# Front in plain f32 and value weights on row halves, in a fused attention and expert kernel

## What was changed

- Transfers: the first key and query weights and the norm vectors come in one transfer ("head") instead of three; the value weights in two halves; the late experts' weights are fetched later.
- Queries and weighed queries of all pairs are single plain f32 products. The four products of a weighing (keys of context and of tokens, for two heads of 64 rows) alternate between the two row halves of TensorE. No high and low parts of queries, query weights and key weights are made.
- Value products alternate between row halves; half of them come before the transposes, and their later steps are cut into halves between maxima.
- Maxima of the first 1024 columns come first for all four parts of the queries, so the last two blocks of transposes come between the maxima.
- Work moves: folds from ScalarE to VectorE (t1), to GpSimd (t2k) and from GpSimd to ScalarE (t2); five row tiles are normalised by GpSimd and one by VectorE, where VectorE had six; two of four row groups are split in the loop.

```diff
-MAXW = COLS // 4 // 2 * 2
-MAXR = -(-(SC - 3 * MAXW) // 2) * 2
+EARLY_COLS = 1024
+LATE_MAX = -(-(COLS - EARLY_COLS) // 4) * 2
+MAX_COLS = [(0, EARLY_COLS // 2), (EARLY_COLS // 2, EARLY_COLS), (EARLY_COLS, EARLY_COLS + LATE_MAX), (COLS - LATE_MAX, COLS)]
-DVE_ROWS = [range(LATS + 3, LATS + FULL // 2), range(LATS + FULL // 2, KT - 4)]
+DVE_ROWS = range(LATS + 3, LATS + 4)
+POOL_ROWS = [range(LATS + 4, LATS + FULL // 2), range(LATS + FULL // 2, KT - 4)]
-BUSY = (10, 8, 6, 7)
+BUSY = (9, 2, 4, 2)
+TURN_LATE_AT = 7
+VALUE_PRODUCTS_AFTER = {4: range(0, 2), 5: range(2, 4)}
+VALUE_HALVES = range(8, 14)
+PADDED = range(1, 5)
+ROWS_LOW = {1: 2, 2: 7, 3: 9}
+ROWS_HIGH = {2: 4, 3: 5}
...
-            act.dma_start(vec_t[:, :], a["vec_t"]).then_inc(vec_in, 16)
-
-            act.dma_start(wk_t[:, 0:P], a["wk_t"][:, 0:P]).then_inc(first_wk_in, 16)
-            act.dma_start(wq_raw[:, 0:P], a["wq_t"][:, 0:P]).then_inc(first_wq_in, 16)
+            act.dma_start(head[:, :], a["head"]).then_inc(head_in, 16)
...
-            def queries_high(p):
+            def queries_out(p):
                 i, n = TURNS.turn(("q", p))
                 dve.wait_ge(filled[i], n)
+                nc.vector.tensor_copy(q[:], misc[:, i, 0:SX]).then_inc(emptied[i], 1)
...
-                use(("q", p), lambda m: split_product(m[:, 0:SX], wq_hi[:, w], wq_lo[:, w], lat_hi[:], lat_lo[:]))
+                use(("q", p), lambda m: mm(m[:, 0:SX], weights, lat_t[:], start=True, stop=True))
...
-            def weigh(p, s):
+            def weigh(p):
...
+                for s in range(2):
...
+                    for h, (i, n) in enumerate(banks):
+                        ins = mm(misc[:, i, SX * s:SX * s + SX], wk[s][HEAD[h], p, :], q[HEAD[h], :], start=True, stop=True)
...
+                for n in quarters:
+                    for o in range(2):
+                        ins = mm(value_bank(2 * g + o)[:, n * P:n * P + P], wv[HEAD[o], 4 * g + n, :], wo_t[HEAD[o], 4 * g + n, :], start=True, stop=True)
...
+            value_products(0, range(4))
             pe.wait_ge(token_rows, 1)
             pe.wait_ge(dve_rows, 1)
             pe.wait_ge(act_rows, 1)
             turn_rows(0)
+            pe.wait_ge(pool_rows, 1)
             turn_rows(1)
...
             for _, _, j in FIRST_MAX:
+                if j == TURN_LATE_AT:
...
+                    turn_rows(2)
+                    turn_rows(3)
+                if j % 4 == 0:
+
+                    pe.wait_ge(cols_high, j // 4 + 1)
+                maxima(0, j, j in PADDED)
+                if j in VALUE_PRODUCTS_AFTER:
+                    value_products(1, VALUE_PRODUCTS_AFTER[j])
+                if j in VALUE_HALVES:
+                    value_weights(VALUE_PARTS + VALUE_HALVES.index(j) // 2, VALUE_HALVES.index(j) % 2)
```

More of the change, by code:

```diff
@@ L199, in build @@
         router_t = sb("router_t", [P, E])
-        vec_t = sb("vec_t", [P, 5])
+        head = sb("head", [P, 2 * P + 5])
+        first_wk, first_wq, vec_t = (head[:, lo:hi] for lo, hi in ((0, P), (P, 2 * P), (2 * P, 2 * P + 5)))
         lat_w = sb("lat_w", [P, 1])
@@ L273, in build @@
         rest_got = sem("rest_got")
-        vec_in = sem("vec_in")
-        first_wk_in = sem("first_wk_in")
-        first_wq_in = sem("first_wq_in")
+        head_in = sem("head_in")
         wk_in = sem("wk_in")
         wq_in = sem("wq_in")
-        value_in = sem("value_in")
+        value_in = [sem(f"value_in{i}") for i in range(2)]
         router_in = sem("router_in")
@@ L374, in value_bank @@
         def value_bank(j):
-            return (o_ps[:, 1, :], score[:, SBANKS - 1, :])[j % 2 if j < 2 * VALUE_PARTS else 0]
+            if j == 0:
+                return score[:, SBANKS - 1, :]
+            return (score[:, 1, :], o_ps[:, 1, :])[j % 2 if j < 2 * VALUE_PARTS else 1]
         block = ctx.enter_context(nc.Block())
@@ L417, in _ @@
                                     pattern=[[-1, P]], channel_multiplier=1)
-            nc.gpsimd.memset(wk[0][0][:, :, 0:1].bitcast(F32), 0.0)
-            nc.gpsimd.memset(wk[0][1][:, :, 0:1].bitcast(F32), 0.0).then_inc(consts_done, 1)
+            nc.gpsimd.memset(wk[0][:, :, 0:1], 0.0).then_inc(consts_done, 1)
+            for e in range(E):
+                nc.gpsimd.memset(expert_no[:, :, e], float(e))
+            nc.gpsimd.memset(weight[:], 0.0)
+            nc.gpsimd.memset(inverse_e[:], float(np.exp(-1.0)))
             link = [0]
@@ L447, in _ @@
                 nc.gpsimd.tensor_tensor(shrunk[:, lo:hi], shrunk[:, lo:hi], rstd[:, lo:hi], ALU.mult).then_inc(rstd_done, 1)
[L448 to L461, removed]
+                for k in POOL_ROWS[h]:
+                    ins = nc.gpsimd.tensor_scalar(rows_in[:, k, 1:D], rows_in[:, k, 1:D], mean[:, k:k + 1], rstd[:, k:k + 1],
+                                                  ALU.subtract, ALU.mult)
+                ins.then_inc(pool_rows, 1)
             pool.sem_inc(lows_done, R32)
-            pool.wait_ge(others_wq_high, 1)
-            nc.gpsimd.tensor_tensor(wq_lo[:, P:], wq_raw[:, P:], wq_hi[:, P:].bitcast(F32), ALU.subtract).then_inc(wq_split, 1)
             for j in range(COL_CHUNKS):
@@ L472, in _, with rows_low @@
                 nc.gpsimd.tensor_tensor(cols_lo[:, c], cols_in[:, c], cols_hi[:, c].bitcast(F32), ALU.subtract).then_inc(cols_split, 1)
-            for g, (lo, hi) in enumerate(GROUPS):
+            def rows_low(g):
+                lo, hi = GROUPS[g]
                 pool.wait_ge(high_set, g + 1)
@@ L496, in _ @@
                                             ALU.subtract).then_inc(lows_done, 1)
+                for g in range(1, len(GROUPS)):
+                    if n == ROWS_LOW[g]:
+                        rows_low(g)
                 at = ((n - LEAD) // KT, (n - LEAD) % KT)
@@ L546, in value_weights_out, with keys_out @@
                 nc.scalar.activation(dst, value_bank(j).rearrange("p (t d) -> p t d", d=D), ACT.Copy).then_inc(value_copied, 1)
-            def keys_high(s, c):
+            def keys_out(s, c):
                 lo, hi = KEY_PAIRS[c]
                 first = 1 - s
[L552 to L555, removed]
-            def queries_high(p):
-                take(("q", p), lambda m: [(q_hi[rows, SX * h:SX * h + SX], m[HEAD[h], 0:SX]) for h in range(2) for rows in HEAD], q_hi_done)
+                take(("wk", s, c), lambda m: [(wk[s][:, lo:hi, first:D], m[:, 0:(hi - lo) * D].rearrange("p (t d) -> p t d", d=D)[:, :, first:D])])
             def weighed_high(p):
-                for s in range(2):
-                    take(("g", p, s), lambda m: [(g_hi[p % 2][:, s, :], m)], g_hi_done)
+                for h in range(2):
+                    take(("g", p, h), lambda m: [(g_hi[p % 2][:, :, SX * h:SX * h + SX], m.rearrange("p (s n) -> p s n", s=2))], g_hi_done)
             def exps(n):
@@ L626, in _ @@
             act.wait_ge(filled[i], n)
[L627 to L634, removed]
+            nc.scalar.activation(lat_t[:], misc[:, i, 0:SX], ACT.Identity, scale=q_affine[:, 0:1], bias=q_affine[:, 1:2]).then_inc(emptied[i], 1)
@@ L635, in _ @@
+            take(("q", 0), lambda m: [(q[:], m[:, 0:SX])])
+            keys_out(1, 0)
             act.wait_ge(rstd_done, 2)
             normalise(0)
-            queries_high(0)
+            weighed_high(0)
+            for j in range(2):
+                cols_high_copy(j)
+            for j in range(2):
+                value_weights_out(j)
+            for j in range(2):
+                cols_copy(j)
             act.wait_ge(rstd_done, 3)
             normalise(1)
[L640 to L657, removed]
+            value_weights_out(2)
@@ L658, in _ @@
+            for j in range(2, COL_CHUNKS):
+                cols_high_copy(j)
+            value_weights_out(3)
+            for j in range(2, COL_CHUNKS):
+                cols_copy(j)
+            value_weights_out(4)
+            rows_high(0)
+            value_weights_out(5)
+            fold(t2, lat_w[:], lat_b[:], t2_done)
+            value_weights_out(6)
+            rows_high(1)
             for n in range(LEAD):
                 exps(n)
+            value_weights_out(7)
             for p in range(PAIRS):
@@ L668, in _ @@
                         split_high(SPLIT_AT.index((p, k)))
+                    for g in (2, 3):
+                        if (p, k) == (0, ROWS_HIGH[g]):
+                            rows_high(g)
                     if k == 0 and p >= 1:
@@ L751, in row_stats, with normalise, fold @@
                 chain(ins)
-            def normalise(h):
-                for k in DVE_ROWS[h]:
-                    r = rows_of(k)
-                    ins = nc.vector.tensor_scalar(rows_in[0:r, k, 1:D], rows_in[0:r, k, 1:D], mean[0:r, k:k + 1], rstd[0:r, k:k + 1],
+            def normalise():
+                for k in DVE_ROWS:
+                    ins = nc.vector.tensor_scalar(rows_in[:, k, 1:D], rows_in[:, k, 1:D], mean[:, k:k + 1], rstd[:, k:k + 1],
                                                   ALU.subtract, ALU.mult)
```

(73 more changed lines are left out.)

205 lines of the change are left out of this document (92 added, 113 removed).

## What the kernel has to compute

```python
lat = layer_norm(x_norm, ln2) * (1 + scale) + shift      # 256 tokens
kv_in = concat(layer_norm(ctx, ln1), lat)                # 1601 + 256 rows of 128
q = lat @ Wq.T;  k, v = split(kv_in @ Wkv.T)             # 16 heads of 64
w = softmax(q k^T / 8);  out = (w v) @ Wo.T;  x = x + out
x = x + shared_expert(norm(x)) + top2_of_16_experts(norm(x))
```

## The kernel as it stood

| | |
|---|---|
| time, median of 3 | 299.72 us (298.72 to 299.96) |
| the profiled execution's own time | 300.99 us |
| its span | 299.2 us (cores 295.7 to 299.2) |
| PE busy | 283.1 us, 95% |
| DVE, ACT, POOL busy | 195.9, 194.2, 203.6 us |
| share of the chain that ended last | PE 82%, DVE 6%, ACT 3%, DMA 3% |

### Its profile

The page is one execution under the profiler, slowest core; times in us unless marked ns, Lnnn a source line. Parts: engine busy times, 40 slices in busy tenths (PEclk is TensorE's granted clock), DMA queues, the critical chain, the costliest instruction groups (busy, mean ns, idle before and its releaser), DMA issues.

```text
span 299.2 us, 4472 instructions; the slowest of 8 cores (295.7 to 299.2 us)
## 1 busy us (share of the span) xinstructions
PE 283.1 (95%) x1467; PEld 231.8 (77%) x1467; DVE 195.9 (65%) x435; ACT 194.2 (65%) x392; POOL 203.6 (68%) x214
## 2 busy tenths in 40 slices
PE   6699899989999998999999999999999999978996
PEld 4476587758888886788888878887888788658995
DVE  3687875784578657875686578668657417347563
ACT  3695696548666855785677568756866797634552
POOL 3388396437787754978777877776888979713553
PEclk9999999999999999999999999999999999999887
DMA  7701710000000000300000000000000000000000
GB/s 167 243 2 43 231 70 2 0 0 0 2 0 0 3 1 0 97 37 0 2 1 0 0 3 0 0 3 0 0 2 0 0 3 0 1 0 0 3 2 18
DMA packets 2405, 7.02 MB, mean 23 GB/s; under 512 B 525, under 2 KB 1230, under 8 KB 2254
## 3 DMA queue, kind: packets, MB, share of 16 engines
q1 hardware_dynamic: 1806, 6.53, 7.4%
q10 hardware_dynamic: 576, 0.20, 0.3%
HBM read 6.60 MB, written 0.13 MB: 22 GB/s over the span
## 4 chain that ended last, share of the span: by engine, by line
PE 82%; DVE 6%; ACT 3%; DMA 3%; issue 3%; POOL 2%; ACTq 0%; DVEq 0%; POOLq 0%
PE score L1047 10%; PE score L1049 10%; PE score L1048 10%; PE o_ps L1047 9%; PE o_ps L1049 9%; PE o_ps L1048 9%; PE misc L1118 7%; DMA early<-in_wq_t 3%; PE misc L1181 2%; PE misc L1180 2%; PE o_ps L1069 2%; DVE part_max L797 1%; PE misc L1078 1%; PE misc L1047 1%; PE misc L1104 1%
## 5 line engine op out<-in xcount | busy, mean ns | idle before, releaser
L495 POOL TENSOR_TENSOR p_lo<-p,p_hi 128x512 fp32r<-128x512 f32 (+1 forms) x116 | 150.6, 1302 | 56.9 <-ACT p_hi L574 47.4
L573 ACT ACTIVATE p<-score 128x512 f32<-128x512 f32 (+1 forms) x120 | 72.3, 602 | 68.3 <-PE score L1049 68.0
L797 DVE TENSOR_REDUCE part_max<-misc 128x1 f32<-128x464 f32 (+1 forms) x128 | 76.4, 636 | 29.6 <-PE misc L1118 27.3
L574 ACT ACTIVATE p_hi<-score 128x512 fp32r<-128x512 f32 (+1 forms) x120 | 71.7, 598 | 0.0
L1047 PE MATMUL o_ps<-p_hi,keys_split 128*128 128x512 f32 (+1 forms) x120 | 49.0, 408 | 0.4 <-POOL p_lo L495 0.3
L1047 PE MATMUL score<-g_hi,keys_split 128*128 128x512 f32 (+1 forms) x120 | 47.8, 398 | 1.1 <-DVE g_hi L808 1.0
L1049 PE MATMUL score<-g_lo,keys_split 128*128 128x512 f32 (+1 forms) x120 | 47.4, 395 | 0.0
L1049 PE MATMUL o_ps<-p_lo,keys_split 128*128 128x512 f32 (+1 forms) x120 | 47.4, 395 | 0.0
L1048 PE MATMUL o_ps<-p_hi,keys_split 128*128 128x512 f32 (+1 forms) x120 | 47.2, 393 | 0.0
L1048 PE MATMUL score<-g_hi,keys_split 128*128 128x512 f32 (+1 forms) x120 | 47.2, 393 | 0.0
L1118 PE MATMUL misc<-keys_split,g_hi 128*128 128x464 f32 x96 | 34.2, 408 | 1.2 <-DVE projections L764 1.0
(11 more groups left out here) (231 smaller groups left out, 477.0 us busy)
## 6 DMA issues: line engine op xcount, KB each, us to landing
early<-in_units SPq DMA_DIRECT2D x2, 960.0 KB, 5.6
early<-in_units SPq DMA_DIRECT2D x1, 1536.0 KB, 7.5
early<-in_ctx SPq DMA_DIRECT2D x2, 384.0 KB, 5.7
early<-in_wv SPq DMA_DIRECT2D x1, 512.0 KB, 7.3
early<-in_wo_t SPq DMA_DIRECT2D x1, 512.0 KB, 9.3
early<-in_wk_t SPq DMA_DIRECT2D x1, 448.0 KB, 10.0
early<-in_wq_t SPq DMA_DIRECT2D x1, 448.0 KB, 10.5
x_in<-in_x SPq DMA_DIRECT2D x1, 128.0 KB, 2.2
```

Source lines behind the costliest of these rows:

```text
L495: nc.gpsimd.tensor_tensor(p_lo[0:k, n % RP, :], p32[0:k, n % R32, :], p_hi[0:k, n % RP, :].bitcast(F32), ALU.subtract).then_inc(lows_done, 1)
L573: nc.scalar.activation(p32[0:k, n % R32, :], score[0:k, n % SBANKS, :], ACT.Exp)
L574: nc.scalar.activation(p_hi[0:k, n % RP, :], score[0:k, n % SBANKS, :], ACT.Exp).then_inc(exps_done, 1)
L797: nc.vector.tensor_reduce(part_max[:, j // 4, j % 4:j % 4 + 1], misc[:, i, 0:width], AX.X, ALU.max).then_inc(emptied[i], 1)
```

## Expected

The prediction took the loop as bound by TensorE, and the front as paced by VectorE's reductions once the first maximum starts. Its sum was 299.7 - 7 (front) - 1.5 (idle time) + 0.3 (plain f32) = 291.5 us, range 288 to 295.5.

## Measured

The kernel now needs 2.7% less time.

The kernel went from 299.46 to 291.39 us (medians), a ratio of 0.9731 with a 95% interval of 0.9707 to 0.9755. The profiled execution took 291.53 us, its span 289.7 us (cores 288.1 to 289.7).

The account below looks back on a forecast made before the run.

Parts of the forecast that it names:

- 7 us from the front: Before the loop: first maximum at about 14 us instead of 19.86, first score near 27.5, about 7 us gained.
- 1.5 us from idle TensorE time in the loop: Loop: query copies and low parts leave VectorE; of 1.6 and 1.2 us idle tensor time, 1.5 us is taken back.
- 0.3 us given back for plain f32: Loop: queries 0.43 us against 0.35, weighing 0.86 against 0.92 if halves overlap; over seven pairs nothing or +0.3 us.
- the head transfer: Front: one transfer replaces three, so keys and queries no longer wait for 9.8 us; no size of its own.
- the main limit: Front, from the first maximum: VectorE sets the pace with 16 reductions of 0.64 us, 10.2 us, ending near 25.5.
- value products on alternating row halves: Front: value products that stretched the reductions to 31.6 us run partly earlier and on alternating halves; no separate size.
- ScalarE might give part back in the first scores: First scores after the front: ScalarE, nearly full by then, may give back part of the 7 us; no size given.
- The strongest counter-case: Row halves do not overlap, weighing 1.72 us, seven pairs add 5.6; GpSimd leaves 3 us of front gain: 301.5 us.

Follow-up runs that it names:

- the three on the loop: Against the kernel after: splitting work of the loop put back (295.44 us), maxima and weighing of pair 1 one tile later (292.95 us), both together (296.15 us).

## Review

### Why the prediction was right, and where its steps were not

The forecast was 291.5 us, made of 7 us from the front, 1.5 us from idle TensorE time in the loop and 0.3 us given back for plain f32; 291.39 us was measured. The sum fits. The front's 7 us came as forecast, the two terms of the loop were both too small, and one step inside the front, on the head transfer, was only partly right.

**Main cause: the front is 7.2 us shorter** (first score at 26.81 us for 33.97, median core), 7 were forecast. Two parts of the change make it. Putting the high and low part work of pair 0 back as spare work, with TensorE kept busy meanwhile, moved the first score to 31.37 us (+4.6); putting all transposes ahead of the first maximum, again with TensorE busy, moved it to 31.23 us (+4.4). Neither alone gives the gain: without the first the weighed queries come at 15.2 us for 10.0, without the second they are ready at 10.2 us and the first reduction still waits until 18.7 to 20.5, for rows and their transposes. The forecast read the main limit rightly: sixteen reductions of 0.64 us on VectorE follow the first maximum whenever it comes. On the slowest core it came at 14.9 us for a forecast 14 (13.9 on the median core), and the reductions took 9.8 us of work and 1.6 us of waits, together about the 11.5 us that the forecast left for them; the first score came at 27.80 us for 27.5. That value products on alternating row halves, partly moved ahead, help here was not tested alone; the waits between the reductions went from 2.8 to 1.6 us. The forecast warned that ScalarE might give part back in the first scores: it did not, TensorE had work in all of the 15 us from the first score on.

**The step on the head transfer was only partly right.** It said that keys and queries would no longer wait for the transfer of the first query weights, which ends at 9.8 us. In the kernel before ScalarE waited for it until 9.82 us to split these weights, and the scaling of the tokens stood behind that in its program, so that the first query came at 10.8 to 12.7 us. In the kernel after, which splits nothing there, it came at 8.2 to 9.1 us on seven cores and at 9.86 on core 6, behind the tokens and not behind weights. But with the head again in three transfers, and still nothing split, the query weights held the query on one core of eight, for 0.61 us. Three other cores had their first score about 2 us later, because the first key weights came late (the first key product at 7.5 to 7.8 us, so not until 9.8 either) and because TensorE was at half clock there until 11 or 12 us. So most of what looked like the price of a transfer in the chain of waits was the splitting that waited for it.

**The idle time in the loop was worth more than 1.5 us.** TensorE's idle time over the loop went from 3.4 to 0.5 us. With only the copies of the splitting work put back on VectorE and ScalarE the loop took 2.6 us more; with the maxima and the weighing of pair 1 also in their old slots 3.0 us more. The 1.3 us of waits at 100 to 130 us came back with the same releaser, so that stall was VectorE emptying the bank of the key weights. The 1.2 us ahead of the maxima of pair 1, at 64 us, did not come back. In the trace of before they follow 3.45 us of query copies and subtractions that VectorE did between these maxima; the experiment had 2.80 us in that place, and there 0.1 us of waiting. With this microsecond the gain comes to about 4.1 us, but for this part the cause is read from the traces and not shown by a run.

**The price of plain f32 was sized wrong.** Forecast were 0 to 0.3 us over seven pairs. A pair takes 0.42 us more (28.11 for 27.69), about 2.9 us over seven. The forecast 0.86 us for the products is right: four steps of about 0.215 us, both halves at once. What it left out is the change between full fp32r products and half-height f32 products: from the last score product ahead of the weighing to the second product behind it, 1.73 us for 1.37, with about 0.1 us added before the first pass, between the first two, and before each of the next two fp32r products. The query adds the rest, about 0.08. This is read from the distances of the passes; no run put the fp32r weighing back alone. So larger gain and larger cost, both missed, left a loop that is 1.18 us shorter where 1.2 was forecast: two errors that cancelled, by luck.

**The clock was not in the sum.** In the profiled execution of before, core 3 had a granted clock of 0.81 from about 277 us on, in the expert stage, and none of the cores had it after. The stretch behind the loop took 35.4 us on core 3 and 33.5 us on core 0, which kept 1.00. This may be why the profiled spans differ by more (9.5 us) than the medians of the times (8.1); of the other executions of before no trace was kept. What brings it on stays open, but two things are the same in all six kernels that have it only there (before, both front experiments with TensorE kept busy, and the three on the loop), in their profiled executions: it begins 12.1 to 13.6 us behind the last reciprocal of the loop, and it takes neighbouring cores by twos (2 and 3, 4 and 5, or 6 and 7), in the kernel before three such pairs. On another chip it came earlier: in the kernel with the head in three transfers, cores 4 to 7 had 0.81 in several stretches of the loop, and there the loop took 246 to 247 us for 228, while cores 0 to 3 kept 1.00. Core 5 there, 190 to 240 us:

```profile
190.00:240.00 50.00, 50.00 (x221) 42.15 (x221) 26.83 (x52) 29.05 (x55) 34.08 (x29) 0.81 0.08 32
```

The Trainium skill, "TensorE: Matmul & The Clock Gate", Part 1, tells of a limiter that takes a whole die to 13/16 of the clock when three of its cores run dense matmuls. The level agrees (0.81), and so does the die of the other chip. The rest does not: in the kernels before and after eight cores ran at 1.00 through some 230 us of loop, 95% busy and more, and where the fall came behind the loop, it left one pair of a die at 1.00 in five of the six kernels.

The lower level of the clock counts in the front too. Three cores of before had it for 3.4 us from 8.1 to 11.9 us on, with first scores at 34.13 to 34.93 us; the other five, at 32.88 to 34.43, did not. How much of the front's 7.2 us hangs on it no run shows.

**The strongest counter-case did not happen.** It had row halves that do not overlap, 5.6 us over seven pairs, GpSimd late with the rows, and 301.5 us in all (its own terms, 299.7 - 3 + 5.6, give 302.3). The trace has one value product of each half starting at 12.57 us and both 0.27 us long, and the weighing's passes of the two halves 7 ns apart. The Trainium skill, "TensorE: Matmul & The Clock Gate", Part 3, says that matmuls in different row groups of the array run at the same time; the trace agrees. GpSimd, with five row tiles more, cost little: TensorE waited 0.3 us for it in the loop.

### What to carry to other kernels

Ahead of a loop, look for the engine that must do a fixed number of steps one after the other, and then for everything that delays its first step: here two independent things did, and with only one of them removed the first score came at 31.4 or 31.2 us for 34.0, not at 26.8. When a product is taken from many fast passes to few slow ones, count the changes of mode at both ends, not only the passes. An experiment that makes TensorE wait where it did not wait before measures the clock too: fill the wait with products of constants, or the delay reads too long, by 1.9 to 2.0 us here. And a wait in the chain names the transfer that came last, not what the waiting instruction was for: ask first whether that instruction is needed.

### What the runs showed of the hardware

- TensorE at half clock: behind idle stretches of 3.94 and 4.46 us the granted clock read 0.50 (the level of 1.2 GHz) and four weighing passes took 1.22 us for 0.70; with the stretches filled it read 1.00 and the first score came 2.0 and 1.9 us earlier.
- When TensorE first comes to full clock differs from core to core of one execution. In the kernel after seven cores have their first clock record at 4.4 to 7.4 us and their first score at 26.20 to 27.23 us; core 6 has them at 10.94 and 27.80 us, and four fillers take 2.05 us there for 1.17 on core 0.
- The fall to 0.81 behind the loop begins 12.1 to 13.6 us after the loop's last reciprocal and takes cores by neighbouring pairs (26 cores of six profiled executions); in five of the six it leaves the other pair of a die at 1.00.
- In a program that gives TensorE both products of one row half and then both of the other, the trace shows the passes interleaved by half all the same, at nearly the same distances as with the alternating program (14 ns between the halves for 7). The time did not change (28.12 us a pair). Whether the order was changed before the chip or in it, no run here tells.
- Small transfers issued beside large ones landed later by their place in the queue: 64 KB of first weights after 6.2 us as second and 8.2 us as third transfer (before), the same 130.5 KB in one transfer after 3.6 us (after), and in three again after 3.0, 6.3 and 8.3 us (core 3 of that run).
